# Forward transforms with 66 moving columns in four column tiles, and conjugate rows written by the copies out of the banks

## The chip, the cores and the metric

One core of one Trainium2 chip runs the whole program. The metric is the device time of one execution in microseconds. The profile is of one execution, with the instructions of TensorE (matmuls as PE, weight loads as PEld), VectorE (DVE), ScalarE (ACT), GpSimd (POOL) and the DMA queues (SP issues most loads).

## The reference, cut to what matters

The input is 8 x 32 images of 128 x 128. Layer 0 is a group norm and a spectral convolution over all frequencies, added to its input. Layer 1 is a group norm, an attention block whose queries, keys, values and output are spectral convolutions, and a two-layer spectral network, each with instance norms. The change touches the two places where a real image is taken to its low frequencies:

```python
X = jnp.fft.rfft2(x, norm='forward')
Xk = jnp.concatenate([X[:, :, :mh, :mw], X[:, :, -mh:, :mw]], axis=2)
Yk = jnp.einsum('bixy,ioxy->boxy', Xk, w)
```

Of the 128 x 65 frequencies only 64 along the height (32 from 0 up and 32 below 0) and 33 along the width are used.

## The kernel before, in words

The kernel is a row of stages, each a block in which every engine has its own instruction list and the engines wait for one another by semaphores. Activations lie as 128 rows y by 8 images x 128 columns w for one channel; a **step** is one such channel (8 images), and a stage has 32 steps in 16 loop turns of two steps (u = 0 and 1, with two buffers each).

A forward transform of a step has two matmul passes. **First pass** (`forward_rows`, L823): for each image the 128 x 128 tile is the stationary operand and the table `f1` the moving one, so that a bank gets, for 128 columns w, the 64 frequencies along the height with their real and imaginary parts: 128 columns, in the order (quarter g, part c, 16 frequencies k) of `ROW_HF` and `ROW_C`. The negative frequencies are computed like the others, though for a real image they are the conjugates of the positive ones. Four images fill one bank; h = 0 and 1 are the two halves of the step, in bank 0 and bank 2. **Copies** (`copy_rows`, L844): three copies of a half-step bring the bank into `rf` in SBUF, once as it is (512 elements per partition) and once turned by a quarter (imaginary part negated into the real places, real part into the imaginary places, 256 elements each). **Second pass** (`forward_cols`, L831): slices of 32 rows of `rf` are stationary, `ga` and `gb` (66 columns each) move, in four column tiles side by side, with two accumulating matmuls for each.

Two stages call them. **Stage 4** (L855 to L966): POOL makes the group-normed input `g` of a step in two operations (L889, L894), PE does the first pass of step n+1 and then the second pass of step n; ACT copies half 0, squares `g` (L931) and copies the spectrum of half 0; DVE copies half 1 and its spectrum (L917, L918) and sums the squares (L957). POOL may overwrite a buffer of `g` when its step two before has been squared, stored and transformed.

**Stage 10** (L1796 to L2039) holds an inverse transform and a forward transform in each step. PE's order in a step: `inv_rows` of n+1 (L1661, L1662), `rows` of n (L827), `inv_cols` of n+1 (L1671), `cols` of n (L840). The second pass of n waits for the copies of n. DVE's order: `copy_rows` of half 0 of n (L851 to L853), `layer_input` of n+1 (L1990), `spectrum` of n (L1999 to L2001, after L840), `sums` of n (L2014), `correlate` (L2009), `spectrum_sums` (L2021, L2022). ACT: copies of the inverse transform (L1679), `copy_rows` of half 1, the Gelu of n+1 (L1930), a store, a square (L1944). POOL: `prepare` of n+2 (L1844, L1848), `filtered` of n (L1862 after L2000, then L1866), `scale_y` of n+2 (L1854).

On the chip every fp32 matmul and weight load of the program appears as two records.

Of the kernel before, what the change touches and what calls it, by code (L numbers as in the profile page):

```python
# [11 lines left out]
B, T, N = 8, 32, 128  # L12
# [5 lines left out]
MF = 33  # L18
# [5 lines left out]
PERGRP = float(T * N * GRP)  # L24
PIX = N * N
EPS = 1e-5
LOW = list(range(16)) + list(range(-16, 0))
HIGH = list(range(16, 32)) + list(range(-32, -16))
KQ = 16
QUARTERS = [(LOW + HIGH)[KQ * g:KQ * g + KQ] for g in range(4)]  # L30
ROW_HF = np.array([QUARTERS[g][k] for g in range(4) for c in range(2) for k in range(KQ)])
ROW_C = np.array([c for g in range(4) for c in range(2) for k in range(KQ)])
# [13 lines left out]
def shape_constants():  # L46

    y = np.arange(N)

    th = 2 * np.pi * np.outer(y, ROW_HF) / N  # L50
    c, s = np.cos(th), -np.sin(th)
    f1 = np.where(ROW_C == 0, c, s) / N
    wf = np.arange(MF)
    tw = 2 * np.pi * np.outer(y, wf) / N
    fr, fi = np.cos(tw) / N, -np.sin(tw) / N
    tj = 2 * np.pi * np.outer(ROW_HF, y) / N
    cc = ROW_C[:, None] == 0
    inv_re = np.where(cc, np.cos(tj), -np.sin(tj))
    inv_im = np.where(cc, np.sin(tj), np.cos(tj))
    inv_w = np.zeros((P, N))  # L60
    m = np.where(wf == 0, 1.0, 2.0)[:, None]
    inv_w[0:MF] = m * np.cos(tw.T)
    inv_w[64:64 + MF] = -m * np.sin(tw.T)
    sym = np.zeros((P, P))
    for r in range(P):
        part = -ROW_HF[r] if ROW_HF[r] != -32 else -32
        r2 = int(np.nonzero((ROW_HF == part) & (ROW_C == ROW_C[r]))[0][0])
        sym[r, r] += 32.0
        sym[r, r2] += 32.0 if ROW_C[r] == 0 else -32.0

    herm, turn = np.zeros((P, P)), np.zeros((P, P))
    for r in range(P):
        if ROW_HF[r] == -32:
            herm[r, r] = 1.0
        else:
            r2 = int(np.nonzero((ROW_HF == -ROW_HF[r]) & (ROW_C == ROW_C[r]))[0][0])
            herm[r, r] += 0.5
            herm[r, r2] += 0.5 if ROW_C[r] == 0 else -0.5
        turn[r + KQ if ROW_C[r] == 0 else r - KQ, r] = -1.0 if ROW_C[r] == 0 else 1.0
    herm_y = herm * np.where(ROW_HF == -32, 0.5, 1.0)[None, :]  # L80

    cov0 = np.where(ROW_HF == 0, 0.0, 1.0)[:, None] * np.ones((1, P))
    energy0 = cov0 * np.where(ROW_HF == -32, 0.5, 1.0)[:, None]
    wt = np.full((P, MF), 128.0)
    wt[:, 0] = 64.0
    wt[:64, :17] = 0.0
    wt[(ROW_HF == -32) & (ROW_C == 1), 0] = 0.0
    lw = np.full((P, JT), 128.0)
    lw[:64, 0] = 64.0

    hf = (np.arange(N) + 64) % N
    t0 = 2 * np.pi * np.outer(y, hf) / N
    g1 = np.concatenate([np.cos(t0), -np.sin(t0)], 1) / N
    wj = 64 - np.arange(NF)
    tj0 = 2 * np.pi * np.outer(y, wj) / N
    ar, ai = np.cos(tj0) / N, -np.sin(tj0) / N
    m0 = np.where((wj == 0) | (wj == 64), 1.0, 2.0)[:, None]
    k0 = np.concatenate([m0 * np.cos(tj0.T), (-m0 * np.sin(tj0.T))[1:64]], 0)
    grp = (np.arange(N)[:, None] // GRP == np.arange(N)[None, :] // GRP) / PERGRP
    return pack([  # L100
        ("f1", f1), ("ga", np.concatenate([fr, -fi], 1)), ("gb", np.concatenate([fi, fr], 1)),
        ("inv_re", inv_re), ("inv_im", inv_im), ("inv_w", inv_w), ("sym", sym), ("wt", wt), ("lw", lw),
        ("g1", g1), ("g2a", np.concatenate([ar, ai], 1)), ("g2b", np.concatenate([-ai, ar], 1)),
        ("cos0", np.cos(t0.T)), ("sin0", np.sin(t0.T)), ("k0", k0), ("grp", grp),
        ("ones", np.ones((P, P))), ("ident", np.eye(P)),
        ("batch", (np.arange(P)[:, None] // (P // B) == np.arange(B)[None, :]) * 1.0),
        ("herm", herm), ("herm_y", herm_y), ("turn", turn), ("cov0", cov0), ("energy0", energy0),
        ("twos", np.full((P, P), 2.0)), ("mask", np.tile(np.eye(KQ), (P // KQ, 1))),
        ("is_re", 1.0 - ROW_C), ("is_im", 1.0 * ROW_C), ("neg_im", -1.0 * ROW_C),
        ("im_dc", (ROW_HF == 0) * 1.0 * ROW_C), ("not_im_dc", 1.0 - (ROW_HF == 0) * ROW_C),  # L110
    ])


def lay_weights(d):

    rows = np.array([(LOW + HIGH).index(h) for h in ROW_HF])
    low_rows = np.array([LOW.index(h) for h in ROW_HF[:64]])
    std = list(range(32)) + list(range(-32, 0))
    order = [std.index(h) for h in LOW + HIGH]

    def packed(w):
        w = w[0]
        full = np.concatenate([w, np.zeros_like(w[:, :, :1])], 2)
        even, odd = full[:, :, 0::2], full[:, :, 1::2]
        return np.concatenate([even[:, low_rows], odd[:, low_rows]], 1).transpose(1, 0, 2)

    def by_row(w):
        return w[:, rows, :].transpose(1, 2, 0)

    def mirrored(w):  # L130
        hs = LOW + HIGH
        out = np.zeros_like(w)
        for j, h in enumerate(hs):
            if -h in hs:
                out[:, j] = w[:, hs.index(-h)]
        return out

    groups = {"small": [], "qk": [], "vp": []}
    for c, name in ((0, "r"), (1, "i")):
        q, k = d["L1_conv_Qcw"][..., c], d["L1_conv_Kcw"][..., c]  # L140
        v = np.zeros((NH, HM, MF), np.float32)
        v[:, :32, :17] = d["L1_conv_Vcw"][0, ..., c]
        q0 = np.zeros((NH, HM), np.float32)
        q0[:, :32] = q[0, :, :, 0]
        groups["qk"] += [("q_" + name, packed(q)), ("k_" + name, packed(k)), ("qrev_" + name, mirrored(q0)[:, rows].T)]
        groups["vp"] += [("v_" + name, by_row(v)), ("vrev_" + name, mirrored(v[:, :, 0])[:, rows].T),
                         ("p_" + name, by_row(d["L1_conv_Pcw"][:, 0, ..., c][:, order]))]
        groups["small"] += [("m0_" + name, by_row(d["L1_conv_m0cw"][:, 0, ..., c][:, order])),
                            ("m1_" + name, by_row(d["L1_conv_m1cw"][:, 0, ..., c][:, order]))]
    for name in ("Qsw", "Ksw", "Vsw", "Psw"):  # L150
        groups["small"].append((name, np.broadcast_to(d["L1_conv_" + name].reshape(1, NH), (P, NH))))
    for name in ("norm1_w", "norm1_b", "attn_w", "attn_b", "norm2_w", "norm2_b", "m0sw", "m1sw", "mon_w", "mon_b"):
        groups["small"].append((name, np.broadcast_to(d["L1_conv_" + name].reshape(1, 1), (P, 1))))
    parts = groups["small"] + groups["qk"] + groups["vp"]
    return pack(parts)
# [44 lines left out]
def build(nc, x, w_all, consts, cat, weights, wat, out):  # L200
# [49 lines left out]
    with whole:  # L250
# [4 lines left out]
        def K(name, lo=0, hi=P):  # L255
            a, n = cat[name]
            return cst[lo:hi, a:a + n]

        ps = [whole.enter_context(nc.psum_tensor(f"bank{i}", [P, 512], F32)) for i in range(8)]
# [107 lines left out]
        with ExitStack() as st:  # L367
# [5 lines left out]
            rf = [t[:, :].rearrange("w (b r) -> w b r", b=B) for t in rowft]  # L373
# [436 lines left out]
        turned = ExitStack()  # L810
# [12 lines left out]
        def forward_rows(pe, i, u, h, tile, row_ps, row_sb):  # L823

            pe.wait_ge(*prev(row_sb[h], i, u))
            for k in range(4):
                last = nc.tensor.matmul(ps[2 * h][:, k * N:(k + 1) * N], tile[:, (4 * h + k) * N:(4 * h + k + 1) * N], K("f1"),  # L827
                                        start=True, stop=True)
            last.then_inc(row_ps[h][u], 1)

        def forward_cols(pe, i, u, h, rf, row_sb, col_ps, col_free):  # L831
# [12 lines left out]
        def copy_rows(eng, copy, scale, i, u, h, rf, row_ps, row_sb, col_ps):  # L844

            eng.wait_ge(*now(row_ps[h], i, u))
            eng.wait_ge(*prev2(col_ps[h], i, u))
            four = rf[:, 4 * h:4 * h + 4, :]
            turned = four[:, :, N:2 * N].rearrange("w n (g c k) -> w n g c k", g=4, c=2)
            v = ps[2 * h][:, :].rearrange("w (n g c k) -> w n g c k", n=4, g=4, c=2)  # L850
            copy(four[:, :, 0:N], ps[2 * h][:, :].rearrange("w (n r) -> w n r", n=4))  # L851
            scale(turned[:, :, :, 0, :], v[:, :, :, 1, :], -1.0)
            copy(turned[:, :, :, 1, :], v[:, :, :, 0, :]).then_inc(row_sb[h], 1)  # L853

        with ExitStack() as st:  # L855
            def sb(name, cols):
# [2 lines left out]
            g = [sb(f"s4_g{u}", CW) for u in range(2)]  # L859
            sq = sb("s4_sq", CW)  # L860
            rf = [sb(f"s4_rowft{u}", CH * 2 * N)[:, :].rearrange("w (n r) -> w n r", n=CH) for u in range(2)]
# [3 lines left out]
            row_sb = sem("s4_row_sb", 2, 1)  # L865
# [107 lines left out]
        with ExitStack() as st:  # L973
# [8 lines left out]
            mean, ex2, r, r_tmp = (sb("s5_" + n, NIMG + 2) for n in ("mean", "ex2", "r", "r_tmp"))  # L982
# [1249 lines left out]
```

## Time and profile before

| | us |
|---|---|
| median of 3 runs | 2522.45 |
| lowest, highest run | 2502.95, 2528.25 |
| the profiled execution | 2507.34 |
| its span | 2505.7 |
| PE, DVE, ACT, POOL busy | 1822.8, 1465.8, 1106.9, 686.9 |

The busy times are sums over stages that have different limits. Stage 4 lies at about 865 to 1004 us of the span and stage 10 at about 1985 to 2262 us; the change touches no instruction of any other stage.

### The profile page before, as it was taken

The numbers are of one execution on the slowest core, as the hardware profiler recorded it, in microseconds if no ns is written. First come the engines' busy times: TensorE is split into PE (matmuls) and PEld (weight loads), VectorE is DVE, ScalarE is ACT, GpSimd is POOL, SyncE is SP. The second block draws the span as 40 slices with busy tenths as digits, with TensorE's granted clock in tenths as the row PEclk, the third lists the DMA queues.
The fourth block names the chain that finished last, engine by engine and source line by source line (L and its number), as shares of the span: only waits on it lengthen the run. The fifth ranks groups of instructions, "written<-read, shape, count | busy, mean of one in ns | idle before, by whom it ended". The sixth has DMA issues, their size and how long they took to land. (4 is left out here: it accounts for less than half of the span.)

```text
span 2505.7 us, 106035 instructions
## 1 busy us (share of the span) xinstructions
PE 1822.8 (73%) x43798; PEld 1565.1 (62%) x43798; DVE 1465.8 (58%) x2859; ACT 1106.9 (44%) x2345; POOL 686.9 (27%) x630
## 2 busy tenths in 40 slices
PE   0599945454699599155079999966999499994676
PEld 0599935444699499145046666622789499984665
DVE  9444424344478577899744444422645578875777
ACT  5233335465333266199034444411334255552554
POOL 0000010000355398400033434300011145542444
PEclk9999977878899799555589999988999799997888
DMA  7244459999688487200000000067267343333887
GB/s 246 96 152 152 151 182 336 347 369 363 224 279 289 143 254 231 80 1 0 35 2 0 0 0 0 0 263 282 61 201 241 117 140 126 131 118 135 325 320 293
DMA packets 225691, 418.69 MB, mean 167 GB/s; under 512 B 11872, under 2 KB 147296, under 8 KB 219104
## 3 DMA queue, kind: packets, MB, share of 16 engines
q1 hardware_dynamic: 157792, 283.13, 34.4%
q10 hardware_dynamic: 63232, 117.72, 12.1%
q0 software_dynamic: 4608, 17.04, 1.8%
q8 instruction: 39, 0.64, 0.1%
q14 instruction: 20, 0.16, 0.0%
HBM read 278.77 MB, written 139.07 MB: 167 GB/s over the span
## 5 line engine op out<-in xcount | busy, mean ns | idle before, releaser
L1661 PE MATMUL bank<-cst,s_chunk 128*64 128x128 f32 x1536 | 223.1, 304 | 103.9 <-POOL s_chunk L2090 73.1
L1367 DVE COPY s_hx<-bank 128x512 f32<-128x512 f32 x264 | 170.0, 686 | 198.3 <-PE bank L1315 198.3
L1661 PEld LDWEIGHTS bank<-cst,s_chunk 128*64 128x64 f32 x1536 | 202.0, 196 | 118.4 <-POOL s_chunk L2090 78.6
L573 PE MATMUL bank<-s_mov,s_w 128*32 128x32 f32 x8320 | 142.2, 241 | 162.0 <-DMA s_w<-in_w 126.5
L1367 ACT COPY s_hx<-bank 128x512 f32<-128x512 f32 x264 | 141.8, 589 | 236.1 <-PE bank L1315 236.1
L573 PEld LDWEIGHTS bank<-s_mov,s_w 128*32 128x32 f32 x8320 | 130.4, 136 | 173.8 <-DMA s_w<-in_w 163.6
L1315 PE MATMUL bank<-s_diag,s_col 32*32 32x256 f32 x8448 | 200.0, 390 | 43.5 <-POOL s_diag L1288 33.4
L1662 PE MATMUL bank<-cst,s_chunk 128*64 128x128 f32 x1536 | 222.7, 303 | 0.0
L1671 PE MATMUL bank<-cst,s_half 128*128 128x128 f32 x1536 | 201.1, 286 | 3.5 <-ACT s_half L1679 3.1
L1662 PEld LDWEIGHTS bank<-cst,s_chunk 128*64 128x64 f32 x1536 | 201.6, 195 | 0.0
L1671 PEld LDWEIGHTS bank<-cst,s_half 128*128 128x128 f32 x1536 | 186.1, 198 | 15.2 <-issue 6.9
L1315 PEld LDWEIGHTS bank<-s_diag,s_col 32*32 32x32 f32 x8448 | 110.8, 103 | 100.7 <-issue 75.2
L1679 ACT COPY s_half<-bank 128x512 f32<-128x512 f32 x192 | 105.9, 585 | 120.1 <-DVE s_res L2211 67.5
L1330 PE MATMUL bank<-s_hx,scratch 128*32 128x128 f32 x4224 | 143.4, 276 | 1.0 <-issue 0.6
L840 PE MATMUL bank<-cst,s_rowft 128*32 128x66 f32 x8192 | 134.0, 222 | 5.0 <-DVE s_rowft L853 3.2
L1287 POOL COPY s_col<-spec_u 128x128 f32 (+1 forms) x66 | 19.2, 291 | 431.7 <-DVEq L1418 217.3
L840 PEld LDWEIGHTS bank<-cst,s_rowft 128*32 128x32 f32 x8192 | 123.0, 110 | 13.3 <-DVE s_rowft L853 3.3
L1330 PEld LDWEIGHTS bank<-s_hx,scratch 128*32 128x32 f32 x4224 | 107.7, 110 | 37.0 <-issue 29.1
L1288 POOL TENSOR_TENSOR s_diag<-s_coef,cst 128x1024 f32<-128x1024 f32 x66 | 127.6, 1934 | 0.0
L585 DVE COPY s_mov<-s_raw 64x416 f32<-64x416 f32 x80 | 30.0, 376 | 163.1 <-DMA s_raw<-xs_d 158.3
L401 PE MATMUL bank<-cst,s_x 128*128 128x256 f32 x512 | 117.2, 382 | 9.5 <-DMA s_x<-in_x 9.5
L682 POOL TENSOR_TENSOR s_n<-s_zero,s_d 128x8 f32<-128x8 f32 (+2 forms) x96 | 99.0, 1061 | 77.4 <-DMA s_d<-ds_d 77.4
(341 smaller groups left out, 4380.0 us busy)
## 6 DMA issues: line engine op xcount, KB each, us to landing
s_w<-in_w SPq DMA_DIRECT2D x80, 832.0 KB, 15.7
s_x<-in_x SPq DMA_DIRECT2D x64, 512.0 KB, 4.7
s_x<-x_d SPq DMA_DIRECT2D x64, 512.0 KB, 4.9
s_y<-y_d SPq DMA_DIRECT2D x64, 512.0 KB, 4.8
xs_d<-s_spec ACTq DMA_DIRECT2D x64, 260.0 KB, 2.3
s_raw<-xs_d SPq DMA_DIRECT2D x32, 520.0 KB, 16.9
ds_d<-s_d POOLq DMA_DIRECT2D x32, 520.0 KB, 11.0
s_d<-ds_d SPq DMA_DIRECT2D x32, 520.0 KB, 3.7
```

Source lines behind the costliest of these rows:

```text
L401: last = nc.tensor.matmul(ps[2 * h + k // 2][:, (k % 2) * 256:(k % 2) * 256 + 256], xin[u][:, b * N:(b + 1) * N], K("g1"), start=True, sto ...
L573: last = nc.tensor.matmul(ps[g][32 * q:32 * q + 32, 32 * jj:32 * jj + 32], wv[:, j, q, :], mcol[:, q, j, :], start=True, stop=True, tile_p ...
L682: nc.gpsimd.tensor_tensor(dst, zeros, src, op).then_inc(negated[u], 1)
L840: last = nc.tensor.matmul(o[rows, :], rf[:, 4 * h + k, part * N + 32 * q:part * N + 32 * q + 32], K(name), start=(part == 0), stop=(part = ...
L1288: nc.gpsimd.tensor_tensor(diag[g][:, :].rearrange("p (m k) -> p m k", k=KQ), coef[:, bass.ds(f * 2 * NH, 2 * NH)].unsqueeze(2).broadcast_t ...
L1315: last = nc.tensor.matmul(ps[bank][32 * q:32 * q + 32, 256 * h:256 * h + 256], col[g][rows, c0:c0 + 32], diag[g][rows, 256 * q:256 * q + 256],
L1330: last = nc.tensor.matmul(ps[6][32 * b:32 * b + 32, g * P:(g + 1) * P], probs_t[:, m * 32:(m + 1) * 32], hx[:, m * P:(m + 1) * P], start=( ...
L1367: op(hx5[:, b0:b0 + 2, :, r, :], ps[bank][:, :].rearrange("p (b n c) -> p b n c", b=2, n=8)).then_inc(bank_sb[bank], 1)
L1661: nc.tensor.matmul(bank[0:64, k * N:(k + 1) * N], s, K("inv_re"), start=True, stop=True)
L1662: last = nc.tensor.matmul(bank[64:128, k * N:(k + 1) * N], s, K("inv_im"), start=True, stop=True)
L1671: last = nc.tensor.matmul(bank[:, k * N:(k + 1) * N], half[:, k * N:(k + 1) * N], K("inv_w"), start=True, stop=True)
L1679: nc.scalar.copy(half[:, :], bank[:, :]).then_inc(half_sb[h][u], 1)
```

## The change

`f1` has 66 columns, cosine and minus sine of the 33 frequencies from 0 to 32, instead of 128. A first-pass matmul of 128 stationary columns becomes four of 32 stationary columns, each in its own column tile, with 66 moving columns. The copies write the rows of `rf` that belong to non-negative frequencies from the results, and those of negative ones with the sign of the imaginary part changed; there are eight of 128 elements for a half-step instead of three. The order of the negative frequencies in `LOW` and `HIGH` is turned round (-1 down to -16, -17 down to -32), and the weights are laid out on the host to match.

```diff
-LOW = list(range(16)) + list(range(-16, 0))
-HIGH = list(range(16, 32)) + list(range(-32, -16))
+LOW = list(range(16)) + [-k for k in range(1, 17)]
+HIGH = list(range(16, 32)) + [-k for k in range(17, 33)]
...
-    th = 2 * np.pi * np.outer(y, ROW_HF) / N
-    c, s = np.cos(th), -np.sin(th)
-    f1 = np.where(ROW_C == 0, c, s) / N
+    th = 2 * np.pi * np.outer(y, np.arange(MF)) / N
+    f1 = np.concatenate([np.cos(th), -np.sin(th)], 1) / N
...
             for k in range(4):
-                last = nc.tensor.matmul(ps[2 * h][:, k * N:(k + 1) * N], tile[:, (4 * h + k) * N:(4 * h + k + 1) * N], K("f1"),
-                                        start=True, stop=True)
+                for q in range(4):
+                    w = (4 * h + k) * N + 32 * q
+                    last = nc.tensor.matmul(ps[2 * h][32 * q:32 * q + 32, k * 2 * MF:(k + 1) * 2 * MF], tile[:, w:w + 32], K("f1"),
+                                            start=True, stop=True, tile_position=(0, 32 * q))
             last.then_inc(row_ps[h][u], 1)
...
-            four = rf[:, 4 * h:4 * h + 4, :]
-            turned = four[:, :, N:2 * N].rearrange("w n (g c k) -> w n g c k", g=4, c=2)
-            v = ps[2 * h][:, :].rearrange("w (n g c k) -> w n g c k", n=4, g=4, c=2)
-            copy(four[:, :, 0:N], ps[2 * h][:, :].rearrange("w (n r) -> w n r", n=4))
-            scale(turned[:, :, :, 0, :], v[:, :, :, 1, :], -1.0)
-            copy(turned[:, :, :, 1, :], v[:, :, :, 0, :]).then_inc(row_sb[h], 1)
+            rows = rf[:, 4 * h:4 * h + 4, :].rearrange("w n (t a b c k) -> w t b c n a k", t=2, a=2, b=2, c=2)
+            v = ps[2 * h][:, 0:8 * MF].rearrange("w (n c f) -> w c n f", n=4, c=2)
+            for b in range(2):
+                f = [v[:, c, :, b:b + 32].rearrange("w n (a k) -> w n a k", a=2) for c in range(2)]
+                same, flipped = (copy, lambda o, i: scale(o, i, -1.0)) if b == 0 else (lambda o, i: scale(o, i, -1.0), copy)
+                copy(rows[:, 0, b, 0], f[0])
+                copy(rows[:, 1, b, 1], f[0])
+                same(rows[:, 0, b, 1], f[1])
+                last = flipped(rows[:, 1, b, 0], f[1])
+            last.then_inc(row_sb[h], 1)
```

## Rows read from the trace of the kernel before

**Rows 1.** Windows of stages 4 and 10: length, busy us (instructions) by engine, granted clock, DMA.

```profile
870.00:1000.00 130.00, 126.52 (x4441) 118.57 (x4444) 96.31 (x187) 84.89 (x189) 123.21 (x62) 0.99 0.82 246
...
2000.00:2250.00 250.00, 247.56 (x5963) 236.06 (x5963) 200.02 (x492) 143.92 (x250) 125.07 (x149) 1.00 0.39 129
```

**Rows 2.** Groups of instructions by line: count, busy us, mean ns, idle before them.

```profile
L840 PE MATMUL bank<-cst,s_rowft 128*32 128x66 f32 x8192 | 134.0, 222 | 5.0 <-DVE s_rowft L853 3.2 <-issue 1.9
L827 PE MATMUL bank<-cst,s_v 128*128 128x128 f32 x512 | 65.7, 281 | 0.0
L851 DVE COPY s_rowft<-bank 128x512 f32<-128x512 f32 x64 | 43.8, 685 | 28.4 <-PE bank L827 28.4
L851 ACT COPY s_rowft<-bank 128x512 f32<-128x512 f32 x64 | 37.5, 585 | 106.8 <-PE bank L827 106.8
L852 DVE TENSOR_SCALAR s_rowft<-bank 128x256 f32<-128x256 f32 x64 | 26.3, 411 | 0.0
L853 DVE COPY s_rowft<-bank 128x256 f32<-128x256 f32 x64 | 26.3, 411 | 0.0
L853 ACT COPY s_rowft<-bank 128x256 f32<-128x256 f32 x64 | 24.4, 381 | 0.0
```

**Rows 3.** Waits of PE from 2000 to 2250 us: total, times, longest.

```profile
PE bank L840 <- issue: 0.7, 1, 0.7
PE bank L1661 <- issue: 0.2, 1, 0.2
```

**Rows 4.** Timeline of one step of stage 10: start, us, engine, line, operation, count.

```profile
2117.16 0.68 DVE L851 COPY s_rowft<-bank 128x512 f32<-128x512 f32 x1
...
2126.87 2.06 PE L840 MATMUL bank<-cst,s_rowft 128*32 128x66 f32 x128
...
2129.00 0.30 DVE L1999 TENSOR_TENSOR s_pr<-bank,small 128x132 f32<-128x132 f32 x1 [0.37 <-PE bank L840]
...
2129.21 0.28 DVE L2000 TENSOR_TENSOR s_prt<-bank,small 128x132 f32<-128x132 f32 x1
...
2129.77 0.76 POOL L1862 TENSOR_TENSOR spec_o<-s_pr,s_prt 128x264 f32 x1 [3.37 <-DVE s_prt L2000]
...
2131.20 2.05 PE L827 MATMUL bank<-cst,s_v 128*128 128x128 f32 x16
...
2131.32 1.92 POOL L1854 TENSOR_TENSOR s_y<-s_y,y_scale 128x1024 f32<-128x1024 f32 x1
...
2132.65 0.61 DVE L2022 COPY cross<-s_prod 128x8 f32 x1
...
2133.09 1.95 PE L1671 MATMUL bank<-cst,s_half 128*128 128x128 f32 x16
2133.18 0.68 DVE L851 COPY s_rowft<-bank 128x512 f32<-128x512 f32 x1
...
2134.11 0.41 DVE L853 COPY s_rowft<-bank 128x256 f32<-128x256 f32 x1
...
2134.97 2.06 PE L840 MATMUL bank<-cst,s_rowft 128*32 128x66 f32 x128
```

**Rows 5.** The copy of L2022 over the whole run: ns min/median/max, first and last start.

```profile
L2022 DVE COPY cross<-s_prod x32: 165/622/1093, 2012.1 to 2260.4; 128x8 f32 x30, 128x8 f32<-128x8 f32 x2
```

**Rows 6.** Timeline at the last step of stage 10.

```profile
2253.62 0.41 DVE L853 COPY s_rowft<-bank 128x256 f32<-128x256 f32 x1
...
2254.09 3.27 PE L840 MATMUL bank<-cst,s_rowft 128*32 128x66 f32 x128 [3.15 <-DVE s_rowft L853]
```

**Rows 7.** Timeline of two small DVE copies out of a bank, in layer 0.

```profile
453.57 0.17 DVE L603 COPY s_d<-bank 128x8 f32<-128x8 f32 x1
453.65 0.16 DVE L604 COPY s_d<-bank 128x8 f32<-128x8 f32 x1
```

**Rows 8.** Windows in the last stage: length, PE busy us, granted clock, DMA.

```profile
2412.00:2414.00 2.00, 1.23 (x12) 1.00 1.02 418
2414.00:2416.00 2.00, 0.18 (x4) 1.00 1.05 397
```

More of the change, by code:

```diff
@@ L116, in lay_weights @@
     rows = np.array([(LOW + HIGH).index(h) for h in ROW_HF])
-    low_rows = np.array([LOW.index(h) for h in ROW_HF[:64]])
+    given = list(range(16)) + list(range(-16, 0))
+    low_rows = np.array([given.index(h) for h in ROW_HF[:64]])
+    low_order = [given.index(h) for h in LOW]
     std = list(range(32)) + list(range(-32, 0))
@@ L141, in lay_weights @@
         v = np.zeros((NH, HM, MF), np.float32)
-        v[:, :32, :17] = d["L1_conv_Vcw"][0, ..., c]
+        v[:, :32, :17] = np.asarray(d["L1_conv_Vcw"])[0, ..., c][:, low_order]
         q0 = np.zeros((NH, HM), np.float32)
-        q0[:, :32] = q[0, :, :, 0]
+        q0[:, :32] = q[0, :, low_order, 0].T
         groups["qk"] += [("q_" + name, packed(q)), ("k_" + name, packed(k)), ("qrev_" + name, mirrored(q0)[:, rows].T)]
```

## The prediction

> **What bounds the kernel now.** The change touches two stages, so I leave the shares of the whole span and read the windows of each stage [rows 1]. In stage 4 POOL is busy 123.21 of 130.00 us: its two operations per step set the pace, about 130/32 = 4.06 us per step. PE is at 126.52 us there, almost as full, but it follows POOL. In stage 10 PE is busy 247.56 of 250.00 us at a granted clock of 1.00 (2.4 GHz), DVE 200.02, ACT 143.92, POOL 125.07. PE's list of waits in that stage has two entries, 0.9 us together [rows 3]: it waits for nobody. From 2117.16 to 2133.18 us the first DVE copy comes round twice [rows 4], so a step takes 16.02/2 = 8.01 us, and PE's four blocks fill it. Here PE is the bound, and the first pass is one of its blocks.
>
> The question is what stands behind PE, and the timeline answers it [rows 4]. I follow the work from one second pass to the next: L840 starts at 2126.87; DVE reads its last bank (L1999 at 2129.00, L2000 at 2129.21); POOL adds the products (L1862 at 2129.77) and, after another product, scales the next input (L1854, 2131.32 to 2133.24); DVE's small copy L2022 ends at 2133.26, its first row copy L851 starts at 2133.18, its last one L853 ends at 2134.11 + 0.41 = 2134.52; the next L840 may then start. L2022 looks harmless, 8 elements, but it takes 0.61 us here and 165 to 1093 ns over the run [rows 5]: it ends 0.02 us after POOL's L1854, at 165 ns it is the copy without POOL beside it. So POOL holds DVE up there, and this loop runs DVE, POOL, DVE, PE. Its length is 2134.52 - 2126.87 = 7.65 us, plus the hop from the copy to PE: at the last step, where PE waited 3.15 us for the copy, L840 started 2254.09 - 2254.03 = 0.06 us after its end [rows 6]. That makes 7.71 us, only 0.30 us under PE's 8.01.
>
> **The change, part by part.**
>
> *First pass on PE.* Removed: per step 16 records of 128 columns, 2.05 us at full clock. Added: 64 records (16 matmuls of each half, two halves, two records each) of the form 128*32 with 66 columns. L840 has exactly that form, 128 records in 2.06 us [rows 4], so 64 take 1.03 us. PE gets 1.0 us per step: 8.0 down to 7.0 in stage 10, 4.1 to 3.1 in stage 4. Over both stages the first pass falls from about 131 us (65.7 in stage 10 alone [rows 2]) to about 66.
>
> *Copies on DVE.* Per half-step 512 + 256 + 256 elements in three operations become eight of 128: the same 1024 elements, five more starts. Starts count, not record lengths, since records overlap: L851 to L853 is 0.93 us for 768 elements in two operations, and first start to last end is 1.34 us [rows 4]. For a short operation, 132 elements go from start to start in 0.21 us (L1999 to L2000, reading a bank like the copies), and 8 elements in 0.08 us [rows 7]; the line through both gives 0.20 us for 128. Eight are 1.60 us, plus 0.08 us for the end of the last (a record of 0.28): 1.68 instead of 1.34, so +0.34 us per step. This lies on the loop above.
> Lower bound: no addition, if the starts are hidden; below it there is nothing, as the elements and the sources stay the same. Upper bound: records end to end. The rows 685 ns for 512 and 411 for 256 [rows 2] give 1.07 ns per element and 137 ns per operation, 274 ns for 128; eight are 2.19 us, +0.85. I take +0.34, since the pair L1999 and L2000 is nearest in size and source.
> The Trainium skill would have it dearer: "VectorE: DVE Perf Modes" (section Terms) has a pipeline flush after every operation, and its side-by-side table about 150 cycles of start. By that page I estimate 298 ns each, +1.04 us per step and some 24 us in all. The trace here does not show operations waiting for the one before to end.
>
> *Copies on ACT.* Records of 585 and 381 ns [rows 2] give 0.80 ns per element and 177 ns per operation, so end to end eight are 8 x 279 = 2.23 us against 585 + 2 x 381 = 1.35: at most +0.9. ACT is busy 84.89/130 x 4.06 = 2.65 us per step in stage 4 and 143.92/250 x 8.01 = 4.6 in stage 10 [rows 1]; it stays under 3.6 of 4.06 and 5.5 of 8.01. I cost it at nothing. What covers it is POOL in stage 4 and the DVE loop in stage 10; if the cover went, it would be 0.9 x 32 = 29 us in a stage.
>
> *Stage 4.* PE, DVE (96.31/130 x 4.06 = 3.0, now 3.35 us) and ACT all stay below POOL's 4.06, and POOL looks back two steps. Nothing gained, nothing lost in the steady part.
>
> *Stage 10.* PE ends its blocks 1.0 us earlier and from then on waits for the copies before L840. The loop becomes 7.65 + 0.34 + 0.06 = 8.05 us against 8.01: +0.04 x 32 = +1 us. PE's gain is taken by the loop, which was just behind it.
>
> *The rest.* Each stage has one first pass before its loop is running or after it has ended: -1.0 + 0.3 in each of two, about -1 us. The new order of negative frequencies is host work and changes no instruction. No DMA and no wait is added; the semaphores are the same.
>
> **Sum:** +1 - 1 = 0 us. Against the profiled execution, 2507.34 us, that is 2507; the median of the three runs stands 15 us higher at 2522.45, so I forecast 2522.
>
> **The rivals.**
>
> *A. The starts are hidden* and the copies cost as before. Loop 7.71 us; PE at 7.0 is under it: (7.71 - 8.01) x 32 = -10 us, 2512. For it: nothing in the rows. Against it: 0.08 us between two copies of 8 elements [rows 7].
>
> *B. The copies run end to end*, +0.85 us. Loop 7.65 + 0.85 + 0.06 = 8.56: +0.55 x 32 = +18 us, 2540. For it: the widths of the new reads and writes (16 elements at a stretch) differ from the pair I used. Against it: L852 writes such stretches now and has the same 411 ns as L853. "TensorEngine Tiling (Array Packing)" in the Trainium skill (section Performance Considerations, PSUM Bottleneck) speaks for B: after tiling, it says, the copies out of the banks may become the bottleneck.
>
> *C. The clock falls*: the slower side. PE will stand still about 1 us in each step of stage 10, where it had no gap. At the last step, after 3.15 us of standing still, L840 took 3.27 us instead of 2.06 [rows 6]. If that happened in every step, the loop would be 1.2 us longer: +39 us, 2561. It decides as soon as L840's mean length rises by more than a few tenths of a us. Against it: in the last stage PE did 1.23 and then 0.18 us of work in two neighbouring windows of 2.00 us, and the granted clock stayed 1.00 [rows 8]; the new gap is shorter.
>
> *D. The change doesn't do what it says*: the four column tiles do not run side by side. Then 64 records cost what 4 x 16 of half the width cost now, 4 x 2.05 x 66/128 = 4.2 us per step; PE needs 10.2 us in stage 10 and 6.3 in stage 4: (10.2 - 8.01 + 6.3 - 4.06) x 32 = +140 us, 2660. Against it: L840 runs so already.
>
> **How the numbers follow.** Forecast 0.62, A 0.12, B 0.16, C 0.08, D 0.02. About 1% (25 us) is what a measurement of this kernel can tell from no change. The forecast, A and most of B lie within it. Faster by over 1% needs 0.8 us per step of stage 10, which no case gives; I leave 0.04 for a loop shorter than read, taken from A. Slower by over 1%: C, D and a fifth of B, 0.13. Within 1%: 0.83. The range runs from the profiled execution less A's 10 us, 2498, to the median with B's 18 us, 2540; it leaves out C and D and a little at each end.
>
> **What would show it.** Right: L827's group has 4096 records and some 66 us; windows of stage 10 with PE at about 88% and clock 1.00, step 8.0 us; PE waits about 1 us per step before L840 for DVE; DVE's row copies start 0.20 us apart; L2022 still long. Stage 4 keeps 4.06 us per step with PE at about 76%. Wrong: a step of 7.7 us (A), 8.5 us (B), L840 above 2.3 us with a clock below 1 (C), L827 longer than now (D). If L2022 fell to 165 ns while the step still changed, my loop through POOL would be wrong.

## The result, and the profile after

| | before | after |
|---|---|---|
| median, us (22 runs each, same chip) | 2507.94 | 2519.30 |
| lowest, highest run | 2498.64, 2534.82 | 2510.36, 2549.25 |
| profiled execution, its span | 2507.34, 2505.7 | 2520.05, 2518.1 |

The ratio of after to before is 1.0048 with a 95% interval of 1.0032 to 1.0063: the changed kernel is 12 us (8 to 16) slower, where the forecast was no change. Ratios here and below leave out the few executions in a slower state of the chip (the medians of the table alone give 1.0045), and of the one trace taken in it, that of the kernel "before, 64" below, with 29 us more in layer 0, only the later stages are read. The 2519.3 us lie near the forecast of 2522 only because that number stood on a median of three runs, 15 us above the profiled execution; that it came near is luck. The 2507 us of the sum were the better base, and against them 12 us are missing.

The page of the changed kernel, its busy times and its instruction queues:

```profile
PE 1778.5 (71%) x46870; PEld 1513.9 (60%) x46870; DVE 1480.5 (59%) x3179; ACT 1122.8 (45%) x2665; POOL 685.6 (27%) x630
...
q8 instruction: 41, 0.67, 0.1%
```

PE did 44 us less work than before (1822.8), and the kernel is slower. Windows of its stages 4 and 10 (columns as in [rows 1]):

```profile
870.00:1000.00 130.00, 94.21 (x5924) 88.84 (x5919) 105.80 (x344) 91.97 (x348) 122.69 (x62) 0.97 0.83 244
...
2012.00:2262.00 250.00, 226.55 (x7444) 209.54 (x7446) 201.42 (x645) 150.94 (x405) 124.82 (x149) 1.00 0.38 128
```

PE fell from 126.52 to 94.21 and from 247.56 to 226.55 us, with POOL unchanged in both: its work was taken out and nothing followed. Groups of the changed lines (answering [rows 2]) and the waits of PE before its second pass in stage 10 (answering [rows 3]):

```profile
L843 PE MATMUL bank<-cst,s_rowft 128*32 128x66 f32 x8192 | 135.0, 223 | 30.5 <-DVE s_rowft L859 22.7 <-issue 7.8
L830 PE MATMUL bank<-cst,s_g 128*32 128x66 f32 x2048 | 38.1, 228 | 53.9 <-POOL s_g L901 53.7 <-issue 0.2
L830 PE MATMUL bank<-cst,s_v 128*32 128x66 f32 x2048 | 36.3, 222 | 1.2 <-issue 1.2
L856 DVE COPY s_rowft<-bank 128x128 f32<-128x128 f32 x128 | 36.0, 281 | 29.0 <-PE bank L830 29.0
```

```profile
PE bank L843 <- DVE s_rowft L859: 19.7, 30, 0.8
```

The timeline of one step of its stage 10 (answering [rows 4]):

```profile
2120.09 1.13 PE L830 MATMUL bank<-cst,s_v 128*32 128x66 f32 x64
2120.39 1.92 POOL L1861 TENSOR_TENSOR s_y<-s_y,y_scale 128x1024 f32<-128x1024 f32 x1
...
2121.91 0.42 DVE L2029 COPY cross<-s_prod 128x8 f32 x1
...
2122.25 0.28 DVE L856 COPY s_rowft<-bank 128x128 f32<-128x128 f32 x1
2122.45 0.28 DVE L857 COPY s_rowft<-bank 128x128 f32<-128x128 f32 x1
...
2123.64 0.28 DVE L859 COPY s_rowft<-bank 128x128 f32<-128x128 f32 x1
2123.97 2.05 PE L843 MATMUL bank<-cst,s_rowft 128*32 128x66 f32 x128 [0.77 <-DVE s_rowft L859]
...
2130.26 0.28 DVE L856 COPY s_rowft<-bank 128x128 f32<-128x128 f32 x1
```

The first row copy comes round after 2130.26 - 2122.25 = 8.01 us, the step of before. The copies start 0.20 us apart, the held copy L2029 ends 0.02 us after POOL's L1861, L843 starts 0.05 us after the last copy's end, and PE stands still 0.77 us before it. That is the forecast loop.

So the 12 us are elsewhere. I went through the span stage by stage, from the first to the last start of one line in each. Stage 10 (the DVE sum into `s_v`) went from 247.8 to 248.9 us, stage 4 (POOL's second operation) from 127.7 to 129.3. The large piece is stage 6, the attention block, of whose code the change touches nothing. These rows are the line that makes its diagonal tiles (count, ns, first and last start), before and after:

```profile
L1288 POOL TENSOR_TENSOR s_diag<-s_coef,cst x66: 1921/1934/1940, 1263.0 to 1619.4; 128x1024 f32<-128x1024 f32 x66
```

```profile
L1295 POOL TENSOR_TENSOR s_diag<-s_coef,cst x66: 1917/1928/1934, 1265.1 to 1629.0; 128x1024 f32<-128x1024 f32 x66
```

356.4 us became 363.9: +7.5. PE is the bound there (98.02 of 100 us busy from 1520 to 1620 us before). Its timeline in the kernel before, and then in the changed one:

```profile
1505.48 1.48 PE L1315 MATMUL bank<-s_diag,s_col 32*32 32x256 f32 x64
1506.89 1.08 PE L1330 MATMUL bank<-s_hx,scratch 128*32 128x128 f32 x32
1507.93 1.48 PE L1315 MATMUL bank<-s_diag,s_col 32*32 32x256 f32 x64
...
1516.39 1.48 PE L1315 MATMUL bank<-s_diag,s_col 32*32 32x256 f32 x64
```

```profile
1512.33 1.71 PE L1322 MATMUL bank<-s_diag,s_col 32*32 32x256 f32 x64
1513.97 1.08 PE L1337 MATMUL bank<-s_hx,scratch 128*32 128x128 f32 x32
1515.01 1.49 PE L1322 MATMUL bank<-s_diag,s_col 32*32 32x256 f32 x64
...
1523.52 1.71 PE L1322 MATMUL bank<-s_diag,s_col 32*32 32x256 f32 x64
```

Of the four blocks of 64 records in a loop turn, one takes 1.71 us instead of 1.48, always the same one. From its start to the next block's it is 1.64 us against 1.41. It is longer in 30 of the 33 turns, and 30 times 0.23 us are 6.9 us, most of the 7.5. The first turn and the last, which are written out ahead of the loop and behind it, take what they took before (2.30 and 1.43 us), and so does the loop's first round (1.43 us). Nobody is waited for inside that block; the same matmuls with the same operands take longer.

The loss is a single gap. In the median of twenty turns, the block's third record starts 208 ns after its second in the changed kernel, and 7 ns after it in the kernel before. Windows of 0.20 us that begin 5 ns after the first record (length, PE busy and number of records, granted clock, DMA), before and after:

```profile
1505.48:1505.68 0.20, 0.20 (x16) 1.00 0.00 0
```

```profile
1512.34:1512.54 0.20, 0.20 (x2) 1.00 0.00 0
```

Both have the full granted clock, but in the second window no record is begun after the second.

What is different for them is where they lie: constants and tiles in SBUF (`f1` shrank by 62 columns), or their own place in PE's instruction list. Ahead of stage 6 the changed kernel has four first passes written out in stage 4 (two in the loop body, one before it, one after), each with 24 more matmuls of four instructions: 4 x 24 x 4 = 384 more. (The lists of ACT and DVE are longer, too; a kernel below settles that rival.)

### The profile page after: what moved, and what is told of

Read it like the earlier page. It is cut to its first block and busy times, and to the rows that moved or that the text cites. A ratio compares the mean times of both kernels' runs of the same rounds, so it can differ in the third digit from the quotient of the medians.

```text
span 2518.1 us, 112819 instructions
## 1 busy us (share of the span) xinstructions
PE 1778.5 (71%) x46870; PEld 1513.9 (60%) x46870; DVE 1480.5 (59%) x3179; ACT 1122.8 (45%) x2665; POOL 685.6 (27%) x630
## 5 line engine op out<-in xcount | busy, mean ns | idle before, releaser
L1322 PE MATMUL bank<-s_diag,s_col 32*32 32x256 f32 x8448 | 206.8, 392 | 44.8 <-POOL s_diag L1295 33.8
L843 PE MATMUL bank<-cst,s_rowft 128*32 128x66 f32 x8192 | 135.0, 223 | 30.5 <-DVE s_rowft L859 22.7
L843 PEld LDWEIGHTS bank<-cst,s_rowft 128*32 128x32 f32 x8192 | 125.2, 111 | 37.6 <-DVE s_rowft L859 28.6
L1295 POOL TENSOR_TENSOR s_diag<-s_coef,cst 128x1024 f32<-128x1024 f32 x66 | 127.3, 1928 | 0.0
```

Of the source, the lines that this page charges most:

```text
L843: last = nc.tensor.matmul(o[rows, :], rf[:, 4 * h + k, part * N + 32 * q:part * N + 32 * q + 32], K(name), start=(part == 0), stop=(part = ...
L1295: nc.gpsimd.tensor_tensor(diag[g][:, :].rearrange("p (m k) -> p m k", k=KQ), coef[:, bass.ds(f * 2 * NH, 2 * NH)].unsqueeze(2).broadcast_t ...
L1322: last = nc.tensor.matmul(ps[bank][32 * q:32 * q + 32, 256 * h:256 * h + 256], col[g][rows, c0:c0 + 32], diag[g][rows, 256 * q:256 * q + 256],
```

## The experiments

Idle matmuls, in the experiments below, are 8 columns wide, write a bank that nobody reads at that time, and are four PE instructions each. "Stage 6" is the length as read above, and "turn" the time from one turn of its loop to the next. The kernels ran in three batches on three chips; each ratio is to the kernel before on the same chip.

**Layout or place in the list?** Four kernels. The first and the last only move addresses in SBUF (a spare constant of 62 columns in the changed kernel, of 2 in the one before); the other two put 32 idle matmuls (128 instructions) at the head of PE's list in stage 5.

```diff
-        ("f1", f1), ("ga", ...
+        ("f1", f1), ("spare", np.zeros((P, 62))), ("ga", ...
```

```diff
+                    for _ in range(32):
+                        nc.tensor.matmul(ps[7][:, 0:8], K("ones"), K("ident")[:, 0:8], start=True, stop=True)
                     pe.wait_ge(means_in, 1)
```

> The changed kernel with 62 unused columns of constants behind f1, so that every tile in SBUF lies where it lay before; no instruction changes. In the changed kernel the attention stage with 32x32 matmuls (L1322; not touched by the change) takes 7.5 us more than before (first to last POOL diagonal 364.0 us against 356.3). If SBUF addresses are the cause: 356 us here and a total about 8 us under the changed kernel, ratio to before about 1.001. If the position of PE's instructions or the order of the frequencies is the cause: 364 us and ratio 1.005.

> The changed kernel with 32 extra small matmuls (128 PE instructions: a weight load and a matmul twice each) put ahead of PE's work in the stage before the 32x32 stage, where PE waits 35 us anyway. The change added 384 PE instructions ahead of that stage; with 128 more it is 512. If the position of PE's instructions is the cause and 256 instructions are one block of it, the stage takes 356 us again and the total is about 8 us under the changed kernel (ratio 1.001). If SBUF addresses or the data are the cause: 364 us, ratio 1.005.

> The kernel before with the same 32 extra matmuls. Position of PE's instructions: this kernel now has the offset of the changed one (384 and 128 differ by 256), so the 32x32 stage takes 364 us instead of 356 and the ratio is 1.003. SBUF addresses or data: 356 us, ratio 1.000.

> The kernel before with 2 unused columns behind f1: all later tiles move by 8 bytes, as in the changed kernel modulo 256 bytes. SBUF addresses: the 32x32 stage takes 364 us, ratio 1.003. Position of instructions, or data: 356 us, ratio 1.000.

| | ratio to before | stage 6, turn, us |
|---|---|---|
| changed kernel, old addresses | 1.0038 [1.0014, 1.0062] | 363.8, 11.19 |
| changed kernel, 128 further | 1.0087 [1.0054, 1.0120] | 356.6, 10.94 |
| before, 128 further | 1.0056 [1.0034, 1.0079] | 361.2, 11.13 |
| before, other addresses | 1.0030 [1.0004, 1.0055] | 357.3, 10.94 |

Addresses do nothing to stage 6; 128 idle instructions give the changed kernel its short turn back and take it from the kernel before. The totals of the two shifted kernels were spoiled: the idle matmuls were not hidden where I had put them. From the end of stage 4 to the first product of stage 5's scores it is 91.4 us instead of 77.4 in the changed kernel, 87.0 instead of 76.6 in the one before. My statement that PE waits there anyway was wrong. The last kernel is 0.3% slower with stage 6 as short as before: a total can move by that much for a reason that I did not find, so the totals decide little here, and I go by the length of stage 6.

**The same where PE does wait; the loop of stage 10; tiles against columns.** The idle matmuls go ahead of the wait for the queries in stage 5. The next two kernels replace the 8-element copy of `spectrum_sums`, which POOL holds up, by a sum over one element: a different operation with the same values.

```diff
+                    for _ in range(32):
+                        nc.tensor.matmul(ps[7][:, 0:8], K("ones"), K("ident")[:, 0:8], start=True, stop=True)
                     pe.wait_ge(u_done, 1)
```

```diff
-                        nc.vector.tensor_copy(per_image(cross0[:, :], i, u), pd[:, 1, :, 0]).then_inc(summed[u], 1)
+                        nc.vector.tensor_reduce(per_image(cross0[:, :], i, u), pd[:, 1, :, 0:1], AX.X, ALU.add).then_inc(summed[u], 1)
```

The fourth keeps the 66 moving columns and the eight copies, without column tiles:

```diff
-                for q in range(4):
-                    w = (4 * h + k) * N + 32 * q
-                    last = nc.tensor.matmul(ps[2 * h][32 * q:32 * q + 32, ...], tile[:, w:w + 32], K("f1"), ..., tile_position=(0, 32 * q))
+                last = nc.tensor.matmul(ps[2 * h][:, k * 2 * MF:(k + 1) * 2 * MF], tile[:, (4 * h + k) * N:(4 * h + k + 1) * N], K("f1"), ...)
```

> The changed kernel with the 32 extra small matmuls (128 PE instructions) a few lines later in the stage before the 32x32 stage, where PE waits 35 us for DVE: at the earlier place they lay on the path. Position of PE's instructions: 32x32 stage 356.5 us, nothing lost elsewhere, total 7.5 us under the changed kernel, ratio to before 1.0018. Rival, the extra time of the changed kernel lies elsewhere: ratio 1.005 as for the changed kernel.

> As the one before, and DVE's copy of 8 elements that POOL holds up in the network's stage (L2029) is made by a tensor_reduce over one element. Theory, the loop through POOL sets the step of the changed kernel: the operation falls from 0.4 to below 0.2 us, the next loop is DVE and ACT alone (copies 1.59, to the sums 3.79, rest 2.42: 7.80 us against 8.01), 32 x 0.21 = 6.7 us less, ratio 0.999. Rival, something else sets the step (the copies on ACT, PE, the banks): step 8.01, ratio 1.0018.

> The kernel before with the same tensor_reduce in place of the held copy (L2022). Theory, PE is the bound before the change: the held time goes, but the step stays 8.01 us, ratio 1.000. Rival, the loop through POOL was the bound before too: step about 7.8, 6 us less, ratio 0.9975.

> The changed kernel with 128 stationary columns again in the first pass: 66 columns move, the eight copies stay, no column tiles, and as many PE instructions as before. Position of PE's instructions: 32x32 stage 356.5 us. The first pass is bounded below by the weight loads (192 ns records, 0.11 us apart), so 1.7 to 2.05 us per step; with the copies the step of the network's stage is 8.0 to 8.1 us. Ratio 1.001. If the column tiles themselves cost something outside their stages, 1.001 too, but with the 32x32 stage at 364 us if the extra 7.5 us do not come from PE's instruction count.

| | ratio to before | stage 6, us | step of stage 10, us |
|---|---|---|---|
| changed, 128 further | 1.0001 [0.9979, 1.0022] | 356.3 | 8.01 |
| the same, copy not held | 0.9997 [0.9974, 1.0021] | 356.5 | 7.77 |
| before, copy not held | 0.9991 [0.9966, 1.0017] | 357.4 | 8.01 |
| changed, no column tiles | 1.0015 [0.9993, 1.0036] | 357.0 | 8.05 |

The first line bears on the result: with the short turn of stage 6 back, no slow-down is left in the total (at most 0.22% by the interval). The changed kernel itself was not timed again on this chip, and the fall from 1.0048 is 0.47%, more than the 7.5 us (0.30%) of stage 6.

The second and third settle the loop. The operation that was 165 to 1093 ns long [rows 5] has one length now; in the changed kernel (first row) the copies behind it start while L1863, POOL's L1861 of the changed kernel, still runs (to 2130.38 + 1.91 = 2132.29 us):

```profile
L2031 DVE TENSOR_REDUCE cross<-s_prod x32: 156/159/163, 2021.3 to 2264.0; 128x8 f32 x30, 128x8 f32<-128x8 f32 x2
...
2130.38 1.91 POOL L1863 TENSOR_TENSOR s_y<-s_y,y_scale 128x1024 f32<-128x1024 f32 x1
...
2131.91 0.16 DVE L2031 TENSOR_REDUCE cross<-s_prod 128x8 f32 x1
...
2131.98 0.28 DVE L856 COPY s_rowft<-bank 128x128 f32<-128x128 f32 x1
```

There the step falls by 0.24 us, and stage 10 from 246.8 to 242.0 us by the line into `s_v`. In the kernel before, the same edit leaves 8.01 us, and no wait of PE there is longer than 0.3 us: PE was its bound. That the two bounds give the same 8.01 us is chance. The 5 us of stage 10 are 0.2% and cannot be told in the totals.

By the Trainium skill, "SBUF — State Buffer" (section Who interferes with whom), a DVE copy can take a port pair that DVE and GpSimd share, and then blocks until GpSimd's instruction, if that was issued first, has ended, while a reduction never contends. The trace agrees: the copy ended with POOL's operation, and the reduction took 156 to 163 ns beside it.

The last line separates the two halves of the change. First passes of the untiled kernel:

```profile
L828 PE MATMUL bank<-cst,s_g 128*128 128x66 f32 x512 | 67.0, 287 | 25.3 <-POOL s_g L899 22.7 <-issue 0.2
L828 PE MATMUL bank<-cst,s_v 128*128 128x66 f32 x512 | 64.0, 278 | 0.0
```

Half the moving columns alone give PE next to nothing (64.0 us against 65.7 [rows 2]); the gain comes with the four narrower stationary tiles side by side (36.3). What the tiles would give with 128 moving columns was not run. PE then fills its step again, and stage 10 takes 248.7 us with PE's gain left out, as it took 248.9 with it. This kernel has PE's list of before in length, and stage 6 is short; it keeps the eight copies, so the longer lists of ACT and DVE are not what lengthens stage 6.

**How far may the list be shifted?** 128 and 384 instructions lengthen the turn, 0 and 512 do not. That looks like a period of 256. Four kernels with idle matmuls at the place that PE waits at (32, 64 and 96 in the kernel before, 64 in the changed one):

> The kernel before with 32 idle matmuls (8 columns, 128 PE instructions) at the place where PE waits for the queries in stage 5, so that every later PE instruction is 128 further on. Theory (only the position modulo 256 instructions counts): like the changed kernel, which is 384 = 256 + 128 further on: stage 6 goes from 356 to between 361 and 364 us, its turn from 10.94 to between 11.13 and 11.19 us. Rival (the change itself, its other data layout or values): stage 6 stays at 356 us.

> The kernel before with 64 idle matmuls (256 PE instructions) at the same place. Theory (position modulo 256): stage 6 stays at 356 us, turn 10.94 us, although the instructions are shifted twice as far as with 32. Rival (more PE instructions slow the loop, whatever the number): 361 us or more.

> The kernel before with 96 idle matmuls (384 PE instructions, as many as the change adds) at the same place. Theory: stage 6 between 361 and 364 us, turn 11.13 to 11.19 us, as with 128. Rival (position does not matter): 356 us. The idle matmuls take some 42 us of PE time there and may lengthen stage 5 by a few us; so stage 6 is judged by its own length.

> The changed kernel with 64 idle matmuls (256 PE instructions) at the same place: 640 instructions beyond the kernel before, 640 = 2 x 256 + 128. Theory (position modulo 256): stage 6 keeps its 364 us, unlike with 32 of them, which brought it back to 356. Rival (any idle work ahead of stage 6 helps it, or any further shift): 356 us.

| | shift against before | ratio to before | stage 6, turn, us |
|---|---|---|---|
| before, 32 | 128 | 1.0007 [0.9993, 1.0022] | 360.8, 11.13 |
| before, 64 | 256 | 1.0008 [0.9979, 1.0037] | 357.6, 10.94 |
| before, 96 | 384 | 1.0002 [0.9990, 1.0013] | 361.6, 11.13 |
| changed, 64 | 640 | 1.0076 [1.0044, 1.0109] | 362.5, 11.18 |

The group of these matmuls, in the kernel before (columns as in [rows 2]), then shifted by 128, by 256 and by 384, and in the changed kernel and that shifted by 128:

```profile
L1315 PE MATMUL bank<-s_diag,s_col 32*32 32x256 f32 x8448 | 200.0, 390 | 43.5 <-POOL s_diag L1288 33.4 <-DVE s_hx L1367 2.6 <-issue 0.6
```

```profile
L1317 PE MATMUL bank<-s_diag,s_col 32*32 32x256 f32 x8448 | 205.4, 390 | 43.2 <-POOL s_diag L1290 33.2 <-DVE s_hx L1369 2.9 <-issue 1.2
```

```profile
L1317 PE MATMUL bank<-s_diag,s_col 32*32 32x256 f32 x8448 | 200.6, 391 | 43.4 <-POOL s_diag L1290 33.3 <-DVE s_hx L1369 2.6 <-issue 0.6
```

```profile
L1317 PE MATMUL bank<-s_diag,s_col 32*32 32x256 f32 x8448 | 206.1, 392 | 42.6 <-POOL s_diag L1290 33.0 <-DVE s_hx L1369 3.1 <-issue 0.5
```

```profile
L1322 PE MATMUL bank<-s_diag,s_col 32*32 32x256 f32 x8448 | 206.8, 392 | 44.8 <-POOL s_diag L1295 33.8 <-DVE s_hx L1374 3.1 <-issue 0.6
```

```profile
L1324 PE MATMUL bank<-s_diag,s_col 32*32 32x256 f32 x8448 | 199.8, 390 | 43.0 <-POOL s_diag L1297 33.2 <-DVE s_hx L1376 2.6 <-issue 0.3
```

200, 205, 201, 206 us of busy time: the position counts, not the number of instructions, and not the change as such. All shifts tried are multiples of 128, and a period of 256 fits them. The mean of one record hardly moves (390 to 392 ns), since records overlap; the loss is in the starts, and a reader who compares means would miss it.

The period can be read off in the open, in stage 5, where 264 matmuls (528 records) are written out without a loop. PE stops in the middle of them. The first pause and the next in the kernel before, and then in the changed one:

```profile
1054.67 2.15 PE L1027 MATMUL bank<-spec_u,spec_o 128*32 128x32 f32 x142 [8.07 <-DVEq L1114]
1058.12 1.94 PE L1027 MATMUL bank<-spec_u,spec_o 128*32 128x32 f32 x128 [1.30 <-issue]
1061.57 1.94 PE L1027 MATMUL bank<-spec_u,spec_o 128*32 128x32 f32 x128 [1.51 <-issue]
```

```profile
1058.24 3.00 PE L1034 MATMUL bank<-spec_u,spec_o 128*32 128x32 f32 x206 [8.08 <-DVEq L1121]
1062.78 1.30 PE L1034 MATMUL bank<-spec_u,spec_o 128*32 128x32 f32 x128 [1.54 <-issue]
1066.23 1.94 PE L1034 MATMUL bank<-spec_u,spec_o 128*32 128x32 f32 x128 [2.16 <-issue]
```

Between pauses lie 128 records, with their weight loads 256 instructions; "issue" means that PE waits for nothing that the profile shows. In all fourteen kernels the first pause comes after 142 records where the shift is 0, 256 or 512, and after 206 (64 records or 128 instructions later) where it is 128, 384 or 640. So the change moved the places at which PE pauses. That the gap in stage 6 is one of these places fits, but no view shows it.

The totals do not follow as cleanly. With 128 and 384 instructions put into the kernel before, stage 6 is 4.4 and 5.2 us longer (0.2%), yet the ratios are 0.07% and 0.02% above 1, and the second interval ends at 0.13%. Of it the trace gives back 0.8 us in stage 5 (122.8 us for DVE's products, L1155, instead of 123.6; 122.8 in all six kernels with the long turn, 123.3 to 123.9 in the others); the rest is in stretches that also differ between kernels that agree there.

## Why the prediction was wrong

The mechanisms of the steady steps in the two touched stages were right, in nearly all their sizes:

- *The loop behind PE.* Forecast 8.05 us, measured 8.01. Its parts: copies 0.20 us apart (forecast 0.20), hop 0.05 (0.06), the held copy still there (median 405 ns). Where only the hold was taken out, the step followed in the changed kernel and not in the one before.
- *First pass on PE.* 36.3 + 38.1 = 74.4 us against the 66 forecast: 64 records take 1.13 us, not 1.03. The difference costs nothing, because PE waits behind them.
- *Copies on ACT.* They start 0.16 us apart (L856 and L857 at 2121.29 and 2121.45 us of the timeline above, rows not shown), and ACT is at 2.87 us per step of stage 4, not up to 3.6; hidden in the steady steps, as said.
- *The rivals.* The copies' starts are not hidden (A) and their records not end to end (B): 0.20 us, between the two. The clock of stage 10 stayed at 1.00 with the gap in it (C). The tiles run side by side (D).

The step that failed is the part called **The rest**: the first passes outside the loops would give about -1 us, and no other instruction was touched. Nothing was put down for the code ahead of, behind and after the two loops but that gain. Two things were wrong with it.

*No other instruction was changed, but later ones were moved.* Making 8 matmuls of a step into 32 is not only a cost where they run. It puts 384 more instructions ahead of a loop that is bound by PE, and one block of that loop takes 0.23 us longer in 30 of its 33 turns: +7.5 us of the 12.4 between the two profiled spans. The shifts show that the place in the list is the cause of these 7.5 us, and that they can be undone.

*The ends of the touched stages gave no gain but a loss.* Stage 4 is 1.6 us longer although its steady step is the same (4.08 us in both). POOL waits longer there in its first steps, by the profile for the stores of `g`; the row of POOL's waits in stage 4, before and after:

```profile
POOL s_g L889 <- DMA g_d<-s_g: 0.7, 2, 0.5
```

```profile
POOL s_g L896 <- DMA g_d<-s_g: 2.8, 2, 1.9
```

That is 2.1 us more, of which the stage shows 1.6. By the stage lengths this goes with the new copies: 127.3 to 128.5 us in the seven kernels with the old first pass, 128.6 to 130.6 in the seven with the new copies. The cause of the wait is open. The store that POOL waits for longest is issued at 872.77 us, no later than before (873.15), and takes up to 5.6 us to land; in the untiled kernel POOL waits there for ACT's square instead (2.8 us).

The end of stage 4 costs time as well. From POOL's last start to the first matmul of stage 5 it is 14.5 us instead of 13.2. The last first pass and the second passes are written out there, a longer list now, and PE pauses in it twice instead of once; the second passes after a pause, before and after:

```profile
1002.35 1.67 PE L840 MATMUL bank<-cst,s_rowft 128*32 128x66 f32 x98 [1.02 <-issue]
```

```profile
1002.12 2.21 PE L843 MATMUL bank<-cst,s_rowft 128*32 128x66 f32 x127 [1.64 <-issue]
...
1005.86 0.76 PE L843 MATMUL bank<-cst,s_rowft 128*32 128x66 f32 x34 [1.53 <-issue]
```

All six tiled kernels pause twice there and the eight others, the untiled one among them, once. So the step counted an edge as 0.7 us gained where 1.3 us were lost.

Stage 10 is 1.1 us longer by its line into `s_v`, nearly all of it in its first three steps. That is not the change's own: the changed kernel shifted by 128 at the place where PE waits has 246.8 us, no more than the kernels with the old first pass (246.8 to 247.8).

The remainder, 12.4 - 7.5 - 1.6 - 1.3 = 2 us between the two profiled spans, lies in stage 10 and in untouched stretches that scatter from kernel to kernel: from the end of stage 6's products to stage 9 it is 207.9 to 214.0 us over all fourteen, with 210.9 before and 214.0 after. I put no cause to it. Open, too, is why the total follows the length of stage 6 in the changed kernel (1.0048, and 1.0001 with the shift) and hardly in the kernel before.

## What to carry to other kernels

Taking work from an engine gains only the distance to the next loop behind it; here that was 0.30 us, and the copies ate it. When an edit unrolls more instructions into an engine's list, compare the loops that come later as well, block by block from start to start: a loop that is bound by that engine can change by 2% without being touched. Whether it did is tested cheaply by idle instructions at a place where that engine waits, and the totals of such a test count only if the trace shows them hidden. In code that is written out, look for idle time with the releaser "issue" at even distances: its places move when the list grows.

## What the runs showed of the hardware

- The same PE loop had a turn of 10.94 us at shifts of 0, 256 and 512 instructions and of 11.13 to 11.19 us at 128, 384 and 640. The extra time is a gap of 0.2 us in one block of 64 records, and the turns written out outside the loop do not have it.
- In 528 written-out records, PE stood still for 1.2 to 2.4 us every 256 instructions, waiting for nothing that the profile shows, in all fourteen kernels.
- "Runtime: NRT & Kernel Launch" in the Trainium skill (section Instruction fetch mechanics) says that an engine's instructions are brought in by blocks of 256, ahead of their use, and that crossing a block costs one step that is mostly hidden. The period in the runs is that number; what is not hidden here is 0.19 to 0.25 us per turn of the loop and 1.2 to 2.4 us per 256 instructions written out. That the fetch itself is the cause no run shows: the instruction queue of the page moved 0.64 MB before and 0.67 MB after.
- fp32 matmuls of 128 stationary columns took as long with 66 moving columns as with 128 (64.0 and 65.7 us for 512 records). With 32 stationary columns in four column tiles, the same products took 36.3 us.
- An 8-element DVE copy beside a GpSimd operation took up to 1104 ns and a one-element sum of the same values at most 163 ns, so the operation can be chosen to get around the hold.
